# Building the count matrix of a graph network: key gathering, low one-hots per pair of blocks, seven products a block, edge lists split for loading

### What is the reference?

```python
h = relu(layernorm(x)); x = x + gat(h, Wq, Wk, Wv, Wo)           # softmax over the edges of a receiver
h = relu(layernorm(x)); neigh = segment_sum(h[src] + edge_attr, dst); x = x + mlp(2*h + neigh)
h = relu(layernorm(x)); agg = segment_sum(h[col], row);          x = x + bn_mlp((1+eps)*h + agg)
h = relu(layernorm(x)); x = x + segment_sum(h[src] * edge_weight[:, None], dst)
```

### Which lines change?

Setup: each edge list is loaded as rows 0 to 111 and rows 112 to 126 instead of 127 rows in one transfer; the wait for the node features and the weights of the layers moves from the end of setup to late in `count_stage`, and so does the small trip of the starts through DRAM. Count stage: four indirect transfers gather the five slots of 98 blocks each, one block to a partition, ahead of the clearing, in place of 392 transfers on SyncE's queue; keys are made for 98 blocks at once. One `tensor_tensor` compares 128 x 1280 f16 elements and makes the ten low one-hots of two blocks, where ten `tensor_scalar` of 128 x 128 did. The high one-hots are laid out with the 49 high parts innermost, PSUM holds a destination's 49 sums in a row of 64, and a block takes seven products instead of ten, with the same 1764 columns in all. The low one-hots are read as weights with a step of ten elements. There are three tiles for the counts instead of two.

```diff
@@ setup_stage
-                    sp.dma_start(rows[0:P - 1, :], io[name][0:whole].rearrange("(p c) -> p c", c=ROW)).then_inc(done, 16)
+                    for a, b in ((0, 112), (112, P - 1)):
+                        sp.dma_start(rows[a:b, :], io[name][a * ROW:b * ROW].rearrange("(p c) -> p c", c=ROW)).then_inc(done, 16)
...
-                act.wait_ge(loaded, 16 * c.setup_loads)
...
-                dve.wait_ge(eps_spread, 1)
-                nc.vector.tensor_scalar(c.eps_plus[:, :], c.psum[3][:, 0:1], 1.0, None, ALU.add).then_inc(place_made, 1)
@@ count_stage, GpSimd and SyncE
+                for q in range(4):
+                    nc.gpsimd.indirect_dma_start(
+                        rows_b[:, q * width_b:(q + 1) * width_b], None, c.packed[:].rearrange("(n o) -> n o", o=1),
+                        bass.IndirectOffsetOnAxis(ap=c.block_starts[0:QUARTER, q:q + 1], axis=0)).then_inc(blocks_gathered[q], 16)
...
-                for g in range(ahead):
-                    load_group(g)
...
-                    sp.dma_start(c.counts[t], tiles[t % 2]).then_inc(stored[t % 2], 16)
-                    if t % 3 == 0 and ahead + t // 3 < GROUPS_B:
-                        load_group(ahead + t // 3)
+                    sp.dma_start(c.counts[t], tiles[t % TILES_B]).then_inc(stored[t % TILES_B], 16)
@@ count_stage, VectorE
+                        if b % 2 == 0:
+                            if pair >= LOWS:
+                                dve.wait_ge(slot_used, PAIR * (pair - LOWS + 1))
+                            nc.vector.tensor_tensor(lows[pair % LOWS], node_h,
+                                                    lo_keys[:, q, b:b + 2, :].rearrange("p b k -> p (b k)").unsqueeze(1)
+                                                    .to_broadcast([P, P, PAIR]), ALU.is_equal)
+                        if b == QUARTER // 2 and q < 3:
+                            make_keys(q + 1)
...
                             nc.vector.tensor_scalar(hot[n % HOT][:, 0:HI * WIDTH[k]], pattern[:, start_of[k]:start_of[k + 1]],
-                                                    keys[:, g, 0, row:row + 1], None, ALU.is_equal)
-                            nc.vector.tensor_scalar(lows[n % HOT], node_h, keys[:, g, 1, row:row + 1], None,
-                                                    ALU.is_equal).then_inc(hot_ready, 1)
+                                                    hi_keys[:, q, k, b:b + 1], None, ALU.is_equal).then_inc(hot_ready, 1)
@@ count_stage, TensorE and ScalarE
-                        nc.tensor.matmul(banks[b % 3][:, 0:half, d], lows[n % HOT], spread[:, 0:half, :],
-                                         start=(k == 0), stop=(k == SLOTS_B - 1), skip_group_check=True)
-                        nc.tensor.matmul(banks[b % 3][:, half:HI, d], lows[n % HOT], spread[:, half:HI, :],
-                                         start=(k == 0), stop=(k == SLOTS_B - 1),
-                                         skip_group_check=True).then_inc(slot_used, 1)
+                        low = lows[b // 2 % LOWS][:, :, b % 2 * SLOTS_B + k]
+                        for d0, d1 in spans[k]:
+                            e = d0 // half
+                            last = nc.tensor.matmul(banks[b % 3][:, d0:d1, 0:HI], low, spread[:, d0 - FIRST_D[k]:d1 - FIRST_D[k], :],
+                                                    start=(k == opens[e]), stop=(k == closes[e]), skip_group_check=True)
+                        last.then_inc(slot_used, 1)
...
-                                         banks[b % 3], ACT.Copy).then_inc(evacuated, 1)
+                                         banks[b % 3][:, :, 0:HI].rearrange("p d h -> p h d"), ACT.Copy).then_inc(evacuated, 1)
```

More of the change, by code:

```diff
@@ L28 @@
 KEY_STEP = 16
-PER_GROUP = 25
-ROWS_B = PER_GROUP * SLOTS_B
-GROUPS_B = -(-BLOCKS // PER_GROUP)
 HOT = 10
+PAIR = 2 * SLOTS_B
+LOWS = 3
+TILES_B = 3
 FEATURE_SLOTS = 36
@@ L124, in setup_stage @@
     with semaphores(nc, "s_") as sem:
-        loaded, tables_stored, zeros_set = sem("loaded"), sem("tables_stored"), sem("zeros_set")
+        zeros_set = sem("zeros_set")
         masks_cleared, masks_made = sem("masks_cleared"), sem("masks_made")
@@ L178, in _ @@
                 load_rows(c.weight, "edge_weight", weights_loaded)
[L179 to L184, removed]
+                sp.wait_ge(packed_stored, 32)
+                sp.wait_ge(weights_loaded, 48)
             @block.scalar
@@ L188, in _ @@
                 full, rest = node_rows(io["x"])
-                act.wait_ge(rows_loaded, 64)
-                act.dma_start(c.eps_one[:, :], io["L2_gnn_eps"].rearrange("(a b) -> a b", a=1)).then_inc(loaded, 16)
-                act.dma_start(tile_view(c.x)[:, 0:FULL_TILES, :], full).then_inc(loaded, 16)
+                act.wait_ge(rows_loaded, 96)
+                act.dma_start(c.eps_one[:, :], io["L2_gnn_eps"].rearrange("(a b) -> a b", a=1)).then_inc(c.inputs_loaded, 16)
+                act.dma_start(tile_view(c.x)[:, 0:FULL_TILES, :], full).then_inc(c.inputs_loaded, 16)
                 for k, name in enumerate(c.weight_names):
-                    act.dma_start(c.mats[:, k, :], io[name]).then_inc(loaded, 16)
+                    act.dma_start(c.mats[:, k, :], io[name]).then_inc(c.inputs_loaded, 16)
                 for k, name in enumerate(c.column_names):
                     act.dma_start(c.cols[:, k:k + 1],
-                                  io[name].rearrange("(p o) -> p o", o=1)).then_inc(loaded, 16)
+                                  io[name].rearrange("(p o) -> p o", o=1)).then_inc(c.inputs_loaded, 16)
                 act.wait_ge(zeros_set, 3)
-                act.dma_start(c.x[0:TAIL, FULL_TILES * D:(FULL_TILES + 1) * D], rest).then_inc(loaded, 16)
+                act.dma_start(c.x[0:TAIL, FULL_TILES * D:(FULL_TILES + 1) * D], rest).then_inc(c.inputs_loaded, 16)
                 act.dma_start(c.table[NODES:NODES_PAD, :].rearrange("(p a) f -> p (a f)", a=2),
-                              c.zeros2[0:(NODES_PAD - NODES) // 2, :]).then_inc(loaded, 16)
-                act.wait_ge(loaded, 16 * c.setup_loads)
+                              c.zeros2[0:(NODES_PAD - NODES) // 2, :]).then_inc(c.inputs_loaded, 16)
             @block.vector
@@ L255, in _ @@
                 nc.vector.tensor_scalar(both[:, 0:4], starts, float(P * ROW), None, ALU.min)
+                nc.vector.tensor_scalar(c.block_starts[0:QUARTER, :], starts, float(P * ROW), None, ALU.min)
                 link(nc.vector.tensor_scalar(both[:, 4:8], starts, float(EDGES - FEATURE_SLOTS * P), None, ALU.min))
                 dve.wait_ge(turned, 2)
-                nc.vector.tensor_copy(starts_i, c.psum[2][0:8, 0:QUARTER]).then_inc(starts_made, 1)
+                link(nc.vector.tensor_copy(c.start_rows, c.psum[2][0:8, 0:QUARTER]))
             @block.tensor
@@ L272, in _ @@
                 last.then_inc(turned, 1)
-                pe.wait_ge(loaded, 16 * c.setup_loads)
-                nc.tensor.matmul(c.psum[3][:, 0:1], c.ones[0:1, :], c.eps_one[:, :], start=True, stop=True).then_inc(eps_spread, 1)
                 pe.wait_ge(dve_step, 9)
@@ L486, in take @@
         at[0] += n
-        assert at[0] <= c.scratch.shape[1]
+        assert at[0] <= 33600
         return c.scratch[:, at[0] - n:at[0]]
-    rows_b = take(GROUPS_B * P).bitcast(I32)
+    width_b = SLOTS_B * P
+    rows_b = take(4 * width_b).bitcast(I32)[0:QUARTER, :]
+    off_b = take(4 * width_b)[0:QUARTER, :]
     rows_f = take(GROUPS_F * P).bitcast(I32)
-    off_b = take(GROUPS_B * P)
     off_f = take(GROUPS_F * P)
-    keys = take(GROUPS_B * 2 * ROWS_B).rearrange("p (g h r) -> p g h r", h=2, r=ROWS_B)
@@ L495, in count_stage @@
[L495 to L499, removed]
+    part = [take(width_b)[0:QUARTER, :] for _ in range(5)]
     shift_i, lo_i, dst_i = (x.bitcast(I32) for x in part[0:3])
     lo_f, key_f = part[3:5]
+    hi_keys = take(4 * SLOTS_B * QUARTER).rearrange("p (q k b) -> p q k b", q=4, k=SLOTS_B)
+    lo_keys = take(4 * SLOTS_B * QUARTER // 2).bitcast(F16).rearrange("p (q b k) -> p q b k", q=4, k=SLOTS_B)
@@ L502, in count_stage @@
+    pattern = take(sum(WIDTH) * HI // 2).bitcast(F16)
+    node_h = take(P * PAIR // 2).bitcast(F16).rearrange("p (l s) -> p l s", s=PAIR)
     column = take(64)
[L503 to L506, removed]
+    first_i, first_f, fq, term = (column[:, k:k + 1] for k in range(4))
@@ L507, in count_stage @@
+    first_i = first_i.bitcast(I32)
+    counts, flags = column[:, 12:14], column[:, 16:20]
+    base_i = column[0:QUARTER, 20:24].bitcast(I32)
+    bases = column[0:QUARTER, 24:24 + 4 * SLOTS_B].rearrange("p (k q) -> p k q", q=4)
+    shift_f = take(GROUPS_F)
     group_i = take(GROUPS_F).bitcast(I32)
-    flags = column[:, 16:20]
     hot = [take(HI * max(WIDTH) // 2).bitcast(F16) for _ in range(HOT)]
-    lows = [take(P // 2).bitcast(F16) for _ in range(HOT)]
-    tiles = [take(HI * P // 2).bitcast(F16) for _ in range(2)]
```

(171 more changed lines are left out.)

51 lines of the change are left out of this document (9 added, 42 removed).

### Where does the old version spend its time?

How to read it: one execution, slowest core, us unless ns; L and a number is a source line. 1 busy time by engine, 2 the same in 40 slices (tenths; PEclk the granted TensorE clock), 3 DMA queues, 4 the chain that set the end, 5 groups by cost and what they waited for, 6 DMA issues and landing times. The chain is left out here.

```text
span 4920.6 us, 72324 instructions
## 1 busy us (share of the span) xinstructions
PE 3883.6 (79%) x26191; PEld 2780.4 (57%) x26191; DVE 2456.7 (50%) x8734; ACT 1140.4 (23%) x1402; POOL 2616.7 (53%) x1708
## 2 busy tenths in 40 slices
PE   1126677884699999999994499999938988369997
PEld 0012233332477777777773388788714444269997
DVE  2227799998366666666663565565550111310000
ACT  0003343442455555555541200000030000200000
POOL 0110288502788787787812788888458885610000
PEclk8557788897899999999997799999969999679998
DMA  1999744423876776767743699999729998177774
GB/s 58 376 399 398 297 110 92 111 107 106 187 121 129 113 135 113 130 122 120 130 99 84 169 252 247 247 254 248 200 28 166 168 166 144 2 288 291 295 298 166
DMA packets 1215633, 881.52 MB, mean 179 GB/s; under 512 B 871908, under 2 KB 1160303, under 8 KB 1189936
## 3 DMA queue, kind: packets, MB, share of 16 engines
q1 hardware_dynamic: 699928, 508.19, 36.8%
q0 software_dynamic: 259664, 162.39, 18.9%
q10 hardware_dynamic: 255688, 206.33, 13.6%
HBM read 445.68 MB, written 273.68 MB: 146 GB/s over the span
## 5 line engine op out<-in xcount | busy, mean ns | idle before, releaser
L413 POOL DMA_INDIRECT dense_weights<-edge_w,place x1612 | 2537.8, 1574 | 937.9 <-issue 436.6
L688 PE MATMUL ps<-arena 128*128 128x256 f16 (+3 forms) x1960 | 559.4, 304 | 342.4 <-ACT arena L720 181.6
L631 DVE TENSOR_SCALAR arena<-arena 128x392 f16<-128x392 f16 (+3 forms) x1960 | 614.7, 315 | 145.2 <-PE ps L690 145.2
L1211 DVE TENSOR_TENSOR arena<-ps,arena 128x512 f32<-128x512 f32 (+1 forms) x637 | 420.7, 661 | 473.9 <-PE ps L1120 471.3
L1110 PE MATMUL ps<-arena 128*128 128x512 f32 (+1 forms) x1274 | 612.9, 571 | 38.0 <-DVE maxima L1193 36.8
L1131 PE MATMUL ps<-arena 128*128 128x129 f32 x4802 | 632.5, 275 | 0.3 <-DVE arena L1211 0.3
L688 PEld LDWEIGHTS ps<-arena 128*128 128x128 f16 x1960 | 200.7, 102 | 707.3 <-DVE arena L633 388.5
L451 PE MATMUL ps<-arena 128*128 128x128 f32 x4802 | 539.3, 276 | 59.7 <-DMA arena<-dense_weights 59.7
L1131 PEld LDWEIGHTS ps<-arena 128*128 128x128 f32 x4802 | 582.4, 191 | 1.4 <-issue 0.5
L451 PEld LDWEIGHTS ps<-arena 128*128 128x128 f32 x4802 | 539.1, 193 | 59.9 <-DMA arena<-dense_weights 59.9
L851 DVE TENSOR_SCALAR arena<-node_numbers,feature_keys 128x128 f32<-128x128 f32 x1764 | 395.1, 315 | 254.5 <-PE ps L825 248.1
(11 more groups left out here) (259 smaller groups left out, 2501.9 us busy)
## 6 DMA issues: line engine op xcount, KB each, us to landing
dense_weights<-arena POOLq DMA_DIRECT2D x49, 3136.0 KB, 25.5
arena<-edge_counts SPq DMA_DIRECT2D x98, 1568.0 KB
arena<-in_edge_attr_dram ACTq DMA_DIRECT2D x196, 576.0 KB
arena<-dense_weights SPq DMA_DIRECT2D x25, 3136.0 KB
edge_counts<-arena SPq DMA_DIRECT2D x49, 1568.0 KB, 5.7
arena<-dense_weights ACTq DMA_DIRECT2D x24, 3136.0 KB
dense_weights<-edge_w,place POOLq DMA_INDIRECT x1612
h_table<-arena SPq DMA_DIRECT2D x16, 640.0 KB
```

Of the source, the lines that this page charges most:

```text
L413: nc.gpsimd.indirect_dma_start(c.dense_weights[:, :], bass.IndirectOffsetOnAxis(ap=c.place[:, j:j + 1], axis=0), c.weight[:, j:j + 1], Non ...
L631: nc.vector.tensor_scalar(hot[n % HOT][:, 0:HI * WIDTH[k]], pattern[:, start_of[k]:start_of[k + 1]], keys[:, g, 0, row:row + 1], None, ALU ...
L688: nc.tensor.matmul(banks[b % 3][:, 0:half, d], lows[n % HOT], spread[:, 0:half, :], start=(k == 0), stop=(k == SLOTS_B - 1), skip_group_ch ...
L1211: nc.vector.tensor_tensor(turned[n % 4][:, 0:m, :], ps_turn[n % 3][:, 0:m * P].rearrange("p (h d) -> p h d", d=P), c.count_tiles[t % 2][:, ...
```

### How fast was the old version?

| what | value |
| --- | --- |
| time, median of 3 runs | 4927.15 us (4923.62 to 4927.96) |
| profiled execution | 4922.6 us, span 4920.6 us |
| busy, share of the span | PE 79%, DVE 50%, POOL 53%, ACT 23% |
| mean granted TensorE clock | 0.895 |
| HBM | 445.68 MB read, 273.68 MB written |
| GpSimd's wait after the last scatter of the build, until the next stage | 231.2 us |

### What happened to the run time?

The kernel now needs 3.7% less time.

The changed kernel takes 4744.78 us (median of 4, 4743.46 to 4745.5) where the kernel before takes 4927.49 on the same chip: a ratio of 0.963, 95% interval 0.9618 to 0.9642, or 183 us less. The profiled execution's span is 4741.7 us.

The account below looks back on a forecast made before the run. GpSimd's path was to end the count stage: start 60 + clearing 515 + scatters 358 = 933 us, next stage near 940 instead of 1170. 4927 - 228 gave about 4700 us, range 4650 to 4755.

Parts of the forecast that it names:

- Clearing starts at 60 us, 68 won: Setup: split lists arrive in about 10 us and the second wait leaves the path; clearing starts at 60 instead of 127.80.
- The ten low one-hots of a pair in one 16-bit operation cost 0.37 to 0.7 us a block: Count stage, VectorE: low one-hots fall from 0.8 us a block to 0.7, or 0.37 at twice setup's pace.
- Another path ends last, GpSimd's clearing and scatters: Count stage: GpSimd, not the blocks, ends last, at 60 + 515 + 358 = 933 us, with 40 either way.
- Clearing takes 470 to 560 us, 515 in the sum: Count stage: clearing, at full DMA rate with more stores from faster blocks beside it, takes 470 to 560 us.
- a next stage at 940 instead of 1170: End of the count stage: the next stage starts near 940 us instead of 1170, 228 us won, nothing behind it changed.
- Blocks stall some 80 us on stores and end near 810: Count stage: the blocks need 60 + 392 x 1.7 + some 80 us of stalls on stores, about 810 us.
- Weights read with a step of ten make TensorE the slowest: Count stage, slower case: weights load several times slower, TensorE over 2.6 us a block, time about 4950; slower: 0.03.

### Why was the prediction right in direction and range, and 45 us short in size?

The forecast was 4700 us, 4650 to 4755; the time is 4745 us, so 183 us were won where 228 were forecast.

The main cause of the gain: the kernel's first stages, setup and the count stage, became 182 us shorter (the next stage starts at 994 us instead of 1176). Two parts of the change bring it. The edge lists, 127 rows in one transfer, came at 26 GB/s; with the rows split as 112 and 15 they are there 55 us earlier, and the split alone made the kernel before 77 us faster (4854 us against 4932). The other part is the four gathers in place of 392 small transfers on SyncE's queue, which had held up the keys (84.6 us of VectorE's waits) and the stores (238 us of ScalarE's). With split lists, gathers, their keys for 98 blocks and the moved waits, but the old one-hots and products, the kernel took 4693 us: the blocks end before GpSimd's scatters. The gathers alone, without those keys and moved waits, were not measured. The new one-hots cost time: with the low one-hots alone put back the kernel took 4698 us, 46 us less than with the change whole.

- *Clearing starts at 60 us, 68 won.* Right, a little small: 53.88, 74 won. The reason given for a part of it was wrong: the wait for the other loads did not have to be moved. With the lists split and that wait kept, clearing started at 51.03, and the matmul behind those loads ran 25 us after the lists instead of 52.
- *The ten low one-hots of a pair in one 16-bit operation cost 0.37 to 0.7 us a block.* 0.37 us: 1280 elements in 0.74 us from start to start are 0.58 ns each (0.63 by the operation's duration of 0.81), where the int32 operation of setup on 1612 elements, 1.84 us long, takes 1.14. The Trainium skill, "VectorE: DVE Perf Modes", section "What auto-detection actually checks", says that a `tensor_tensor` whose tensors are all 16-bit with step one runs two elements a cycle; the trace agrees, a last dimension of ten that repeats over 128 rows included.
- *Another path ends last, GpSimd's clearing and scatters.* Right: with 50 of its 180 scatters moved to a later stage the next stage started 94 us earlier, and the time fell by 91 us.
- *Clearing takes 470 to 560 us, 515 in the sum.* This is the step that failed: it took 597 us, to the first scatter at 650.67. The other terms erred the other way. The start was 6 us earlier, and the scatters took 338 us instead of 358, at 1.85 us each with nothing beside them (358 was also read a little long from the kernel before, where they ran from 593 to 946, 353 us). So the sum of start, clearing and scatters, 60 + 515 + 358 = 933, became 54 + 597 + 338 = 989, outside the 40 us that the forecast allowed either way. That the time lies in the range all the same is in part luck: without the 26 us of the two opposite errors it would have been about 4770 us (an estimate from this sum), above 4755. The 228 us won do not follow either from a next stage at 940 instead of 1170: that is 230, and in the kernel before it started at 1176.
- *Blocks stall some 80 us on stores and end near 810.* Wrong, and a part of the error above. They never waited for a store and ended near 658. All their stores but the last thus fell into the clearing: 157.4 MB of zeros and 48 x 1.61 = 77.1 MB of counts at some 403 GB/s (the changed kernel's windows between 100 and 600 us show 398 to 407) need 582 us. At 2.0 us a block the stores take 100 GB/s of it, and clearing needs 157.4 / 303 = 519 us; with the low one-hots put back it took 534. Both estimates are 15 us short of the measured times, and their difference, 63 us, is the measured one. The forecast worked out no such rate for its 515. At its own 1.7 us a block, without stalls, the stores take 118 GB/s and clearing 552 us; the rest is that blocks took 1.475 us, at the fast end of its 1.5 to 1.85.
- *Weights read with a step of ten make TensorE the slowest.* They cost more, not several times more: a load takes 138 ns instead of 98, and TensorE stays behind VectorE (37 of 50 us busy).

### What carries over to other kernels?

When two queues share the DMA rate and the stage's end waits for only one of them, what the other sends faster is taken from the one that matters: ask what a faster engine sends out, and when. Before making an engine faster, find what ends the stage once it is faster; here moving 50 scatters, an edit of two numbers, was worth 91 us, and the faster low one-hots cost 46. Keep small transfers off the queue that issues the large stores, and look at every large load's rate in GB/s: 26 where others reach 400 was put right here by one edit.

### What did the runs show of the hardware?

- The transfers of 127 rows of 6448 bytes ran at 26 GB/s and 0.06 of the 16 DMA engines, the share of one of them; rows 0 to 111 and 112 to 126 as two transfers brought both lists by 10.7 us. The Trainium skill, "DMA: Bandwidth & Descriptors", section "Why a DMA increments its semaphore by 16 and not by 1", says that a transfer is spread over the largest number of engines, at most 16, that divides the outermost dimension of both its sides, and gives one engine for 127 partitions. These runs agree for 127 rows; what 112 and 15 rows take each can't be told apart here.
- Clearing and stores together moved 406 GB/s with 34 blocks in 50 us and 405 with 26. ScalarE never waited for a store in either kernel, so the stores took what they needed and the clearing got the rest.
- An f16 weight load of 128 x 128 with a step of ten elements took 138 ns, a contiguous one 98 ns (lowest, median and highest between 300 and 400 us, in ns, below: the changed kernel, then the one with the low one-hots put back), though the granted clock was the higher for the first (1.00 between 200 and 250 us, against 0.83).

```profile
L679 PEld LDWEIGHTS ps<-arena x469: 135/138/171, 300.6 to 400.0; 128*128 128x128 f16 x157
...
L674 PEld LDWEIGHTS ps<-arena x343: 95/98/119, 299.9 to 399.7; 128*128 128x128 f16 x172
```

- The granted clock (1.00 is the level of 2.4 GHz, 0.50 that of 1.2) of the stretch from 100 to 650 us was 0.93 to 1.00 in the changed kernel, though TensorE was busy for only 36 to 38 of 50 us; with the low one-hots put back one by one, and the same seven products, it was 0.76 to 0.86 between 100 and 500 us with 40 to 44 of 50 us busy. Which property of the stream makes the difference stays open.
- GpSimd's scatters came 1.85 us apart with nothing beside them (27 in 50 us) and moved next to no bytes, with 0.22 of the DMA engines busy. Each was 1.55 us of the instruction and 0.30 us to the next, with no wait on a DMA between most of them.
